# Two pairs of attention layers run as one pipeline each, with the last batches of the first beside the first of the second

### What does this kernel compute?

```python
# l0x: cross attention to ctx, 8 heads of 64;       x = x + softmax(q k^T / 8) v Wo + bo
# l0f: causal self attention, 16 heads of 64, rope; a = attention(xn) + xn, xn = rmsnorm(layernorm(x))
# l0m: shared + 31 routed experts (top 3), GELU;    x = x + (shared + routed + an + a)
# l1x: cross attention to ctx, 16 heads of 8;       x = x + attention
# l1f: causal self attention, 16 heads of 8 (4 key heads), rope
# l1m: 8 experts (top 2), SiLU gated
# l2x: x = x + [layernorm(x), mean over tokens of ctx] W^T + b
```

### What does the change do?

`two_layers` replaces two calls of `batches`: the last three steps of the first layer (its own batch being 15, 16 and 17, the latter two only drains) are merged with the steps -2, -1 and 0 of the second, by each piece's relative place in its engine's order. So the second layer's fronts begin in the step of the first layer's last scores, for both pairs (JOIN is 17 in both). Loops run over steps 3 to 12; the other steps are written out. The waits at the border are set to the first layer's counts. The variances of the first 12 batches are taken one step earlier. The context sums become one VectorE reduction per batch of `l0x` (`CS`), and the product that uses them moves behind the router of `l0m`. The ones and zeros of V8 are written in the third step of `l0f`. And `residual` waits until all tokens are split for the experts, not only for the gates.

```diff
+JOIN = {"l0x": 17, "l1x": 17}
...
-        DVE=[("M", 0, "own"), ("M", 1, "own"), ("OP", 0, "before"), ("N", 0, "own"), ("C", 0, "last"), ("C", 1, "last"),
+        DVE=[("M", 0, "own"), ("M", 1, "own"), ("CS", 0, "next"), ("OP", 0, "before"), ("N", 0, "own"), ("C", 0, "last"), ("C", 1, "last"),
...
+        def two_layers(eng, kind, n1, do1, n2, do2, ahead={}, after={}):
+            def work_of(n, do, own):
+                order = ORDER[n][kind]
+                return [(j / len(order), do, what, u, own + AWAY[whose]) for j, (what, u, whose) in enumerate(order)
+                        if 0 <= own + AWAY[whose] < B]
+
+            def steps(*layers):
+                for n, _, own in layers:
+                    if (n, own) in ahead:
+                        ahead[n, own]()
+                for _, do, what, u, b in sorted((w for n, do, own in layers for w in work_of(n, do, own)), key=lambda w: w[0]):
+                    do(what, u, b // 2, b % 2)
+                for n, _, own in layers:
+                    if (n, own) in after:
+                        after[n, own]()
+
+            def middle(n, do):
+                with eng.Fori(1, (B - 3) // 2) as i:
+                    for own in (1, 2):
+                        for what, u, whose in ORDER[n][kind]:
+                            do(what, u, i, own + AWAY[whose])
+
+            for own in range(-2, 3):
+                steps((n1, do1, own))
+            middle(n1, do1)
+            for own in range(B - 3, B + 2):
+                steps((n1, do1, own), (n2, do2, own - JOIN[n1]))
+            for own in range(B + 2 - JOIN[n1], 3):
+                steps((n2, do2, own))
+            middle(n2, do2)
+            for own in range(B - 3, B + 2):
+                steps((n2, do2, own))
...
             def residual(name):
-                pool.wait_ge(step(name + ".gates"), 1)
+                pool.wait_ge(y_split, CHUNKS * stage_no[name] + CHUNKS)
...
+            def later_tokens(n):
+                power(n, 1)
+                pool.wait_ge(rooted, part_at[n] + 2)
+
+            def behind_first():
+                later_tokens("l0f")
+                pool.tensor_scalar(csum[:, :], csum[:, :], 1.0 / P, None, ALU.mult).then_inc(step("csum.scaled"), 1)
+                for s in range(2):
+                    pool.memset(V8[s][:, :, 8:9], 1.0)
+                    pool.memset(V8[s][:, :, 9:32], 0.0)
...
-            def context_sums():
-                pe_.wait_ge(in_w1, 16 * 4)
-                bk, full = front_begin("csum", 0)
-                for b in range(B):
-                    last = pe_.matmul(bk[:, b:b + 1], CTX[:, b, :], part_one, start=True, stop=True)
-                last.then_inc(full, 1)
-            attention(LAYERS[0], {B: context_sums, B + 1: context_rows_of})
-            attention(LAYERS[1])
+            two_layers(pe_, "PE", "l0x", attention(LAYERS[0]), "l0f", attention(LAYERS[1]))
...
-            attention(LAYERS[2])
-            attention(LAYERS[3])
+            two_layers(pe_, "PE", "l1x", attention(LAYERS[2]), "l1f", attention(LAYERS[3]))
...
+                    if what == "CS":
+                        dve.wait_ge(cT_ready[slot], 16 * (s // 2 + 1) + 16 * i)
+                        dve.tensor_reduce(col(csum, b), cT[slot][:, :], AX_X, ALU.add).then_inc(csum_made, 1)
```

More of the change, by code:

```diff
@@ L88 @@
 EXPERTS = [
-    dict(name="l0m", steps=32, group=4, halves=1, gated=False, up=P, wcols=2 * P + 1, gates=32, front=4),
+    dict(name="l0m", steps=32, group=4, halves=1, gated=False, up=P, wcols=2 * P + 1, gates=32, front=5),
     dict(name="l1m", steps=8, group=2, halves=2, gated=True, up=4 * P, wcols=6 * P, gates=8, front=4),
@@ L333, in build @@
         summed, added, rec_ready, roped = sem("summed"), sem("added"), sem("rec_ready"), sem("roped")
-        in_bias = sem("in_bias")
+        in_bias, csum_made = sem("in_bias"), sem("csum_made")
         recip_ready = pair("recip_ready")
@@ L366, in build @@
         front_at, n = {}, 0
-        for name, uses in [("l0x", 4 * B), ("csum", 2), ("l0f", 7 * B), ("l0m", 5), ("l1x", 4 * B), ("l1f", 4 * B),
+        for name, uses in [("l0x", 4 * B), ("l0f", 7 * B), ("l0m", 6), ("l1x", 4 * B), ("l1f", 4 * B),
                            ("l1m", 5), ("l2x", 4), ("l2m", 4), ("turn_w3", 4), ("routed3", 2)]:
@@ L425, in turn_dest @@
             return score_bank[u] if L["dim"] == 8 and u < 3 else turn_bank
[L427 to L458, removed]
@@ L730, in do @@
                         z, dst = u // 2 - 1, (qT, kT)[u // 2 - 1][t]
-                        pool.wait_ge(scored, unit_no(L, i, s, 0) - L["units"])
+                        if isinstance(i, int) and 2 * i + s < 2:
+                            pool.wait_ge(scored, unit_no(LAYERS[0], PAIRS - 1, s, 0) + LAYERS[0]["units"])
+                        else:
+                            pool.wait_ge(scored, unit_no(L, i, s, 0) - L["units"])
                         r, k = place(front_at[n], L["front"], i, s, u)
@@ L737, in do @@
                         b = 2 * i + s
-                        if isinstance(b, int) and b in (0, 2):
+                        if isinstance(b, int) and b in ((0, 2) if n == "l1x" else (0,)):
                             power(n, b // 2)
@@ L772, in do @@
                         pool.tensor_tensor(dst[t][:, 0:cols], rope_a[z][:, 0:cols], rope_b[z][:, 0:cols], ALU.add).then_inc(roped, 1)
-                batches(pool, "POOL", n, do)
+                return do
             def residual(name):
-                pool.wait_ge(step(name + ".gates"), 1)
+                pool.wait_ge(y_split, CHUNKS * stage_no[name] + CHUNKS)
                 for g in range(CHUNKS):
@@ L838, in _ @@
                 pool.tensor_tensor(dst, src, less, ALU.subtract).then_inc(step("l0f.weights"), 1)
[L839 to L843, removed]
-            attention(LAYERS[1])
+            power("l0f", 0)
+            def later_tokens(n):
[7 more added lines that the diff above has]
+                    pool.memset(V8[s][:, :, 9:32], 0.0)
+            two_layers(pool, "POOL", "l0x", attention(LAYERS[0]), "l0f", attention(LAYERS[1]), ahead={("l0f", 2): behind_first})
             power("l0m")
@@ L860, in _ @@
             power("ctx")
-            attention(LAYERS[2])
-            attention(LAYERS[3])
+            two_layers(pool, "POOL", "l1x", attention(LAYERS[2]), "l1f", attention(LAYERS[3]),
+                       ahead={("l1f", 2): lambda: later_tokens("l1f")})
             power("l1m")
             residual("l1m")
-            r, k = front_use("csum", 1)
+            r, k = front_use("l0m", 4)
             pool.wait_ge(f_drained[r], k + 1)
@@ L911, in _, with attention @@
         def _(act):
-            def attention(L, after_second=None, ahead_of={}):
+            def attention(L):
                 n, units = L["name"], L["units"]
@@ L978, in do @@
                         h0 = 8 * (u - 5)
-                        act.wait_ge(weighed, unit_no(L, i, s, 0))
+                        if isinstance(i, int) and 2 * i + s < 2:
+                            act.wait_ge(weighed, unit_no(LAYERS[0], PAIRS - 1, s, 0) + LAYERS[0]["units"] + 4)
+                        else:
+                            act.wait_ge(weighed, unit_no(L, i, s, 0))
                         act.wait_ge(f_full[r], k + 1)
@@ L989, in do @@
                         act.activation(V8[t][:, :, 0:8], split(bk[:, 0:P], 16), ACT.Copy).then_inc(f_drained[r], 1)
-                batches(act, "ACT", n, do, after_second=after_second, ahead_of=ahead_of)
+                return do
             def turned_stream(n, **how):
@@ L1040, in _ @@
             act.activation(BT[:, :], turn_bank[0:32, 0:P], ACT.Copy).then_inc(step("l0f.bias"), 1)
-            def context_sums():
-                r, k = front_use("csum", 0)
-                act.wait_ge(f_full[r], k + 1)
-                act.activation(csum[:, :], f_bank[r][:, 0:B], ACT.Copy, scale=1.0 / P).then_inc(f_drained[r], 1)
             def exponentials(n, E):
@@ L1051, in exponentials @@
                 act.activation(sel[:, :, 0:E], left[:, :, 0:E], ACT.Exp).then_inc(step(n + ".rest"), 1)
-            attention(LAYERS[0], after_second=sines, ahead_of={B: context_sums})
-            r, k = front_use("csum", 1)
+            two_layers(act, "ACT", "l0x", attention(LAYERS[0]), "l0f", attention(LAYERS[1]), after={("l0x", 0): sines})
+            turned_stream("l0m", scale=vec["gamma2"])
+            exponentials("l0m", 31)
+            r, k = front_use("l0m", 4)
             act.wait_ge(f_full[r], k + 1)
             act.activation(batch_rows[:, :], f_bank[r][0:B, 0:P], ACT.Copy).then_inc(f_drained[r], 1)
-            attention(LAYERS[1])
-            turned_stream("l0m", scale=vec["gamma2"])
-            exponentials("l0m", 31)
             experts(EXPERTS[0])
-            attention(LAYERS[2])
-            attention(LAYERS[3])
+            two_layers(act, "ACT", "l1x", attention(LAYERS[2]), "l1f", attention(LAYERS[3]))
             turned_stream("l1m", scale=vec["l1f_ln2"])
```

(51 more changed lines are left out.)

### What did one profiled run look like?

One profiled execution on the slowest core, in us unless ns is written; L12 is line 12 of the kernel. 1 busy time (PEld: TensorE's weight loads), 2 busy tenths in 40 slices (PEclk: granted clock), 3 DMA queues, 4 the chain that ended last, 5 costly groups with the idle time before them and its releaser, 6 DMA issues.

```text
span 1478.0 us, 29706 instructions
## 1 busy us (share of the span) xinstructions
PE 1272.7 (86%) x9739; PEld 920.4 (62%) x9782; DVE 954.9 (65%) x2171; ACT 742.8 (50%) x2136; POOL 463.2 (31%) x519
## 2 busy tenths in 40 slices
PE   3888789999987999997989799987998799998834
PEld 2767667777764566655777677764665565666513
DVE  2766366676668555566667666658666787556687
ACT  3667245565562344445777577762222242334574
POOL 6600156666654100014221322222001324774100
PEclk9999699999998999999999999998999899999977
DMA  8000000000001555551000000001224016560000
GB/s 274 8 7 22 1 1 1 0 0 0 0 2 65 164 189 191 191 175 36 1 0 0 1 2 0 0 2 45 79 78 142 1 29 156 161 158 27 1 0 29
DMA packets 37431, 82.80 MB, mean 56 GB/s; under 512 B 5074, under 2 KB 18514, under 8 KB 37236
## 3 DMA queue, kind: packets, MB, share of 16 engines
q1 hardware_dynamic: 37364, 81.94, 18.0%
HBM read 80.27 MB, written 1.64 MB: 55 GB/s over the span
## 4 chain that ended last, share of the span: by engine, by line
PE 61%; ACT 15%; DVE 12%; issue 7%; SPq 2%; DMA 1%; POOL 1%; ACTq 0%; DVEq 0%; POOLq 0%
PE score_bank L1427 15%; ACT h_all L924 10%; PE f_bank L1460 7%; PE f_bank L1211 5%; PE score_bank L1289 5%; PE turn_bank L1305 4%; PE turn_bank L1460 4%; PE out_bank L1460 3%; PE out_bank L1345 3%; PE out_bank L1314 2%; SPq L528 2%; PE score_bank L1280 2%; PE out_bank L1354 1%; DVE work L1778 1%; PE f_bank L1239 1%
## 5 line engine op out<-in xcount | busy, mean ns | idle before, releaser
L1427 PE MATMUL score_bank<-parts 128*128 128x512 f32 x1040 | 390.0, 497 | 6.1 <-DVE parts L1869 5.4
L924 ACT ACTIVATE h_all<-score_bank,top_score 128x128 f32<-128x128 f32 x896 | 282.4, 402 | 115.1 <-DVE top_score L1766 115.1
L1427 PEld LDWEIGHTS score_bank<-parts 128*128 128x128 f32 x1040 | 198.6, 192 | 157.5 <-issue 117.6
L1766 DVE TENSOR_REDUCE top_score<-score_bank 128x4 f32<-128x512 f32 x224 | 143.0, 682 | 137.7 <-PE score_bank L1289 137.7
L1460 PE MATMUL f_bank<-h_all,wset 128*128 128x512 f32 x260 | 137.8, 612 | 24.6 <-DVE h_all L1966 14.8
L1013 ACT ACTIVATE h_all<-score_bank,wset 128x512 f32<-128x512 f32 x128 | 87.9, 687 | 124.0 <-PE score_bank L1427 123.8
L1954 DVE TENSOR_TENSOR h_all<-work,h_all 128x512 f32<-128x512 f32 x124 | 88.9, 718 | 87.2 <-ACT h_all L1013 87.0
L1305 PE MATMUL turn_bank<-CF,h_all 128*128 128x128 f32 x512 | 83.3, 286 | 42.7 <-DVE work L1778 23.0
L702 POOL TENSOR_TENSOR small<-small,half_neg 128x4 f32<-128x4 f32 (+4 forms) x25 | 37.7, 1509 | 257.3 <-DVE small L1739 129.3
L1305 PEld LDWEIGHTS turn_bank<-CF,h_all 128*128 128x128 f32 x512 | 56.0, 143 | 69.0 <-ACT h_all L924 23.0
L1009 ACT ACTIVATE rope_c<-score_bank 128x512 f32<-128x512 f32 x66 | 39.4, 598 | 115.5 <-PE score_bank L1427 102.4
(11 more groups left out here) (398 smaller groups left out, 2610.6 us busy)
## 6 DMA issues: line engine op xcount, KB each, us to landing
work<-gates_l0m SPq DMA_DIRECT2D x62, 512.0 KB, 3.7
W0X<-gates_l2m SPq DMA_DIRECT2D x32, 256.0 KB, 3.9
CTX<-gates_l2m SPq DMA_DIRECT2D x32, 256.0 KB, 3.9
wset<-in_l0m SPq DMA_DIRECT2D x32, 128.5 KB, 3.5
W0X<-gates_l1m SPq DMA_DIRECT2D x8, 512.0 KB, 3.7
wset<-in_l1m SPq DMA_DIRECT2D x8, 384.0 KB, 3.2
CTX<-gates_l1m SPq DMA_DIRECT2D x6, 512.0 KB, 3.7
big<-in_w0f SPq DMA_DIRECT2D x4, 512.0 KB, 8.0
```

The lines of the kernel that those rows point to most:

```text
L924: last = act.activation(held[c][:, P * m:P * m + P], score_bank[c][:, P * m:P * m + P], ACT.Exp, bias=top_score[c][:, m:m + 1], **sums)
L1427: last = pe_.matmul(bk[:, :], wt[s % 2][:, col:col + P], y[:, x], start=(part == 0), stop=(part == len(parts_of) - 1))
L1766: dve.tensor_reduce(top_score[c][:, :], split(score_bank[c][:, :], HEADS), AX_X, ALU.max, negate=True)\
```

### What were the times without the change?

| | us |
|---|---|
| median of 3 runs (lowest to highest) | 1477.8 (1473.95 to 1485.4) |
| the profiled execution: its own time, its span | 1479.8, 1478.0 |
| TensorE busy | 1272.7 (86%) |
| VectorE busy | 954.9 (65%) |
| ScalarE busy | 742.8 (50%) |
| GpSimd busy | 463.2 (31%) |

### What happened to the run time?

Change in run time: -2.9%.

The changed kernel takes 1435.91 us (median, 1435.62 to 1436.73) beside 1478.75 us for the kernel before: 42.8 us less, ratio 0.9708, 95% interval 0.967 to 0.9747. The profiled execution's span is 1434.2 us.

A forecast was written before the change was run, and what follows sets the result against it. It took the attention pairs to be bound by the hand-over between layers, pipeline drain then fill, with no engine full. Savings of 19 (first hand-over, net), 4 (second) and 5 us (residual) sum to 28, giving 1450 us, range 1438 to 1464.

The forecast's parts named there:

- the hand-overs: Between the layers of each attention pair: first 43.1 us to about 21, minus 22; second, 18.1 us, minus 4.
- the charge of 2 us for the context sums: First layer's loop: sixteen small VectorE reductions replacing TensorE's context sums were to add 2 us.
- the 5 us for taking GpSimd away from VectorE's split: Residual waiting until the router's tokens are split: minus 3 us after the first pair, minus 2 after the second.
- The two joined steps: First hand-over: two steps loaded with seven fronts and their rotations, 10 to 11 us each, against 8.0 for a plain step.
- Alone it should take about half: Router's token split on VectorE: six operations, about 9 us beside GpSimd, were to take about half without it.
- The give-back that was expected: The twelve moved GpSimd operations then meet the first experts' splits, so only minus 3 us was counted there.

### Why was the prediction too careful?

The forecast was 1450 us (1438 to 1464), 28 us less; measured are 1435.9, 42.8 less. The direction holds, and so does the largest term, the hand-overs. The step that failed is the charge of 2 us for the context sums in the first layer: that layer became 5.9 us shorter, because of a term that the forecast did not have, the table loads in its loop. Besides, the 5 us for taking GpSimd away from VectorE's split were too few: 7.0 measured. And 2.9 us of the gain between the two profiles are luck.

**Main cause of the gain: the hand-overs.** This is where 24.3 of the 43.8 us between the two profiles lie. Joined, the stretch from the last scores of the first layer to the first scores of the second takes 22.2 us instead of 43.1 (forecast 21), and 14.7 instead of 18.1 for the second pair (forecast 14). Undoing the overlap alone, in both pairs, cost 18.3 us in time (1456.07 beside 1437.78). The two joined steps were sized well (10 to 11 us each forecast, 22.2 for both). What was off is the reason for the size of the gain: it was put down to joined steps replacing a chain, and the clock was not counted. Without overlap but with all else changed the stretch took only 30.8 us (22.1 with it, in the same series of runs). So 8.7 us are overlap, and 12.3 of the 43.1 are gone without it. Most of these are the sixteen products. TensorE's weighted sums and output products of the last batch but one, before the change:

```profile
159.17 1.93 PE L1345 MATMUL out_bank<-work,V 128*64 128x128 f32 x16 [0.78 <-DVE work L1778]
161.03 6.99 PE L1502 MATMUL f_bank<-CF,CTX 128*128 128x1 f32 x32
167.88 2.06 PE L1354 MATMUL out_bank<-W0X,oT 128*128 128x128 f32 x8
```

and in the changed kernel without overlap:

```profile
155.66 1.09 PE L1366 MATMUL out_bank<-work,V 128*64 128x128 f32 x16 [0.78 <-DVE work L1786]
157.48 1.16 PE L1375 MATMUL out_bank<-W0X,oT 128*128 128x128 f32 x8 [0.72 <-ACT oT L967]
```

From the start of the one to the start of the other it is 8.7 us and 1.8: 6.9 of the 12.3. The other 5.4 lie behind, where the same matmuls take up to twice as long before (1.98 us against 1.09 for the next weighted sums) and where two products with the context row (1.1 us), which the change moves behind the router, stood too. The granted clock over the stretch was 0.68 before and 0.94 in that run. The clock does not follow from the sixteen products alone: with one in their place it stayed at 0.69, and the stretch became 4.8 us shorter. What set it is not shown.

**"I charge 2 us" for the context sums inside a tight loop: the wrong sign for that stretch.** The sums cost almost nothing. Each VectorE reduction takes 0.28 us, and the steps take 8.04 us with it and 7.97 without (the kernel before with its table loads removed), so about 1 us over the layer. But the first layer, to the start of its last scores, got 5.9 us shorter, since the new program writes out the steps up to 2 of the first layer and no longer enters the loop right behind the sine. Before, ScalarE came into the loop with the sine's table, and a table load of 1.28 us stood in each of its seven rounds and made every second step 8.8 us instead of 8.0. A single exponential put behind the sine in the kernel before removed the loads and took 6.1 us off (1472.8 beside 1478.87). Moved back straight before the loop in the changed kernel, the sine brought a load into each of five rounds, and steps of 8.9 us with them. Executions of one kernel differ by up to 2.9 us in this layer, so it is the steps that show it. The rows were there to read: seven loads on one line inside a loop whose functions need one table. The Trainium skill's page "ScalarE: Activation LUTs", section "What ACT_TABLE_LOAD costs", gives about 1283 ns for a load, and this trace agrees (1283 ns in every row). It adds a drain of about 1380 ns to each; here the load at 137.13 us starts 0.02 us after the activation before it ends, and the next starts 0.01 us behind the load, so no such drain shows.

**"Alone it should take about half": the split takes less than a third.** Six VectorE operations behind the gates took 9.1 us beside GpSimd and take 2.9 alone (434.15 to 437.04). This could have been read before the change: 12 us ahead of the gates the kernel before runs six operations of the same lines and shapes while GpSimd rests, in 2.9 us, with a cast of 0.43.

```profile
450.62 0.43 DVE L1868 CAST parts<-rope_a 128x512 fp32r<-128x512 f32 x1
```

Behind the second pair it was worse, 10.4 us, since one cast of 0.43 us took 3.74 beside a GpSimd operation of 3.60 us; it is now 2.9. The give-back that was expected is real (after the change one operation of the next weights takes 2.85 us at 985.47 us, beside that same GpSimd operation), but it does not eat the gain. Releasing the residual early again cost 3.8 us at the first experts and 3.2 at the second, 6.6 in time; forecast were 3 and 2. The Trainium skill's "GPSIMD Engine Reference", section "1. Specifications", says that GpSimd shares its SBUF interfaces with VectorE and contends with VectorE operations that run in a two-port mode or have two SBUF inputs. For the split's operation with two SBUF inputs the rows agree (1.75 us beside GpSimd, 0.68 alone). The cast has one input, and no row shows in which mode it runs (0.43 us alone, 1.37 and 3.74 beside GpSimd).

**Not from the change.** 2.9 us of the 43.8 between the two profiles lie near the end. From GpSimd's power operation over six batches in the last layer (1385.16 us before, 1344.23 after) to the end the profile before takes 92.8 us and the one after 90.0. The windows of the stretch that differs, before and then after, have TensorE's clock at 0.72 and 1.00 (columns: start and end, length, busy time and count of TensorE, its weight loads, VectorE, ScalarE and GpSimd, then clock, DMA share and GB/s):

```profile
1385.00:1397.00 12.00, 8.42 (x34) 4.41 (x32) 6.72 (x26) 3.78 (x10) 2.61 (x4) 0.72 0.00 0
```

```profile
1344.00:1353.20 9.20, 5.84 (x35) 3.25 (x33) 6.80 (x26) 3.87 (x10) 2.63 (x4) 1.00 0.01 2
```

The kernel before with the exponential behind the sine took 89.9 us there, and so did the kernel before with one context product; the changed kernel took 89.9 in a second profile too, and 92.8 without overlap. So both values occur among the kernels before and among the changed ones.

**The sum.** Measured one at a time, by medians: overlap 18.3, table loads 6.1, context products 8.5, residual 6.6; together 39.5 of the 42.8 us. That this comes so near is in part luck, since the tests start from different kernels and their medians vary by some us. By the stretches of the profiles the same four are 13.6, 5.9, 4.8 and 7.0, together 31.3 of 43.8, and 2.9 more are not from the change. The rest is not assigned; 7.4 us of it lie in the first hand-over (20.9 less 8.7 and 4.8), where the clock is higher after the change. The earlier variances and the moved writes to V8 were not run alone.

### What carries over to other kernels?

When a table load stands on a line inside a loop that uses one function only, look at what the engine ran just before the loop: here one call of the loop's function in between took the load out of all seven rounds. Off the critical path is not out of the way: a GpSimd pass that starts on the same signal as a short chain of VectorE casts can stretch that chain threefold, and here letting it start when the chain ends was worth 6.6 us, more than its early start. And where two pipelines meet, count besides drain and fill the work that was parked in the gap and the clock in it.

### What did the runs show of the hardware?

TensorE's granted clock in the same hand-over differs between programs and between executions. It was 0.68 in the kernel before, with the stretch at 43.1 us, and 0.78 with one exponential more in the layer ahead, with 39.0 us. In both a wait of about 2.5 us for VectorE's copies comes just before matmuls run at half speed (1.2 of 2.4 GHz): the weighted sums of the last batch but one take 1.93 and 1.98 us, those of the batch ahead 1.09. The wait alone does not explain it: in the changed kernel without overlap it is as long (2.47 us), and the weighted sums behind it take 1.09. With the layers joined, the hand-over took 22.2 and 22.1 us at a clock of 0.92 in two profiles of the changed kernel, and 20.6 at 1.00 in those with the residual released early and with the sine moved, which run the same program there.

Kernels without the overlap spread over 7 to 13 us between executions (before 1473.36 to 1483.51, before with one context product 1467.02 to 1479.72, changed without overlap 1453.42 to 1460.81), the changed kernel over less than 3. The hand-over is not the only source: with the sine straight before the loop the joined kernel spread over 8.8 us (1437.90 to 1446.73). Where that arose is not shown.
